# First expert layer: router weights copied to all partitions and multiplied into the gates, down products in transposed form, summed over experts in PSUM from the sixth expert on

## The chip, the cores and the metric

One core of one Trainium2 chip. The time is the device time of one execution in microseconds (us), as the median of the runs shown. TensorE (PE) multiplies, VectorE (DVE), ScalarE (ACT) and GpSimd (POOL) work on elements, SyncE (SP) issues the transfers. Each engine works through its own list of instructions in order and waits on semaphores for the others.

## The reference

A decoder of two layers over `x` of 8 sequences with 128 tokens of 128 features, in float32. Each layer has three residual steps, each on a layer norm of `x`. The change touches only the last step of the first layer, the expert layer with 16 routed and 2 shared experts:

```python
def _L0_ffn_ref(hidden_states, router_w, bias, gate_w, up_w, down_w, sh_gate_w, sh_up_w, sh_down_w):
    ...
    x = hidden_states.reshape(-1, D)
    topk_idx, tw = _route(x, router_w, bias)      # 4 of 16 experts for each token, weights scaled by 2.5
    combine = (jax.nn.one_hot(topk_idx, E, dtype=tw.dtype) * tw[..., None]).sum(1)
    h = jnp.einsum('td,edf->etf', x, gate_w)
    u = jnp.einsum('td,edf->etf', x, up_w)
    y = jnp.einsum('etf,efd->etd', jax.nn.silu(h) * u, down_w)
    routed = jnp.einsum('etd,te->td', y, combine)
    sh = jax.nn.silu(x @ sh_gate_w) * (x @ sh_up_w) @ sh_down_w
    return (routed + sh).reshape(hidden_states.shape)
```

Every expert is computed for every token; an expert that was not picked has weight 0 there. Before it stand a gated recurrence and an attention over a context, behind it the second layer (two attentions and an expert layer with 8 experts).

## The kernel before

The order of all instructions is written by hand. Each engine has its own block of code, and semaphores tie the blocks together; there is no scheduler.

The expert layer works in 36 steps, numbered `n`. A step is one expert `e` (0 and 1 are the shared pair, 2 to 17 the routed ones) and one half of the tokens, `h`: four sequences, 512 tokens. `place(n)` gives both; from step 6 on it is `(n // 2, n % 2)`, but for steps 33 and 34, which are swapped. In one step

- PE makes gate and up of the step, `gate_up` (L1183 to L1185): the transposed tokens (features on partitions) run as 512 moving columns through the weights. Numbers are kept in two float16 parts, high and low, so each product is three matmuls: 6 of 512 columns. They land in one of three pairs of PSUM banks, `GATE` and `UP`.
- ACT makes `silu` of the gate (L788).
- DVE multiplies it with up into `gated` (`gate`, L1665).
- ACT rounds that to float16, `gated_hi` (L792), and POOL subtracts for the low part, `gated_lo` (L612).
- PE makes the down product, `down` (L1317 to L1319). `gated` is the stationary side, 128 tokens at a time, the down weights the moving one: 4 x 3 matmuls of 128 columns. The result has tokens on partitions, in bank `bk4` or `bk5`.
- DVE adds it to `x_all`, times the router's weight of each token (`add_experts`, L1874): four instructions of 128 columns, one for each sequence. The weight is one number per partition.

PE runs three steps ahead: behind `down(n)` it issues `gate_up(n + 3)`. ACT's list is `silu(n)`, `gated_high(n)`, `silu(n + 1)`, and so on, with the rounding of an expert's weights (`weights_high`, L682) in every second step between the two; POOL's is `gated_low(n)`, with the weights' low part (`weights_low`, L513) ahead of it in every second step. DVE's list is `add_experts(n)`, `gate(n + 3)`. In the steps 3 to 7 DVE also computes the routing of each half of the tokens. SP loads the weights of expert `e` (192 KB) into one of three slots once those of `e - 3` are split. Behind the last step DVE starts the norm of the first two sequences for the attention that follows.

Steps 6 to 29 run in a loop of the program over `p` = 1 to 4, six steps each; the rest is written out.

## Time and profile before

| | us |
|---|---|
| median of 3 runs | 459.12 (457.78 to 460.11) |
| the profiled execution | 458.96 |
| its span, first to last instruction | 456.9 |
| busy: PE, DVE, ACT, POOL | 406.1, 353.7, 277.6, 167.9 |
| steps 3 to 35 of the expert layer | about 111 to 188 |

The page of the profile gives for each engine the busy time, and for groups of equal instructions their mean duration and the idle time before them with what ended it. A timeline lists instructions in order of time. A matmul's duration is modelled with its way through the array: what one costs in a full queue is the distance from its start to the next one's start. PEclk is the granted clock of TensorE, 1.00 being the full one.

### The profile page before, as it was taken

How to read it: one execution, taken by the hardware profiler on the slowest of the kernel's cores; microseconds unless marked ns; L12 is line 12 of the kernel's file. 1: busy time of each engine (PE TensorE's matmuls, PEld its weight loads, DVE VectorE, ACT ScalarE, POOL GpSimd, SP SyncE). 2: the span in 40 equal slices, each digit the busy share in tenths (PEclk: the TensorE clock that was granted, in tenths of full speed). 3: DMA queues.
4: the chain of work that ended last, by engine and by line, in shares of the span. 5: the costliest groups of instructions: out<-in, count | busy, mean ns of one | idle time of the engine just before them, and what ended most of it. 6: DMA issues, size and time to landing. Idle time of an engine off the chain costs nothing.

```text
span 456.9 us, 12363 instructions
## 1 busy us (share of the span) xinstructions
PE 406.1 (89%) x4726; PEld 263.3 (58%) x4726; DVE 353.7 (77%) x906; ACT 277.6 (61%) x431; POOL 167.9 (37%) x300
## 2 busy tenths in 40 slices
PE   8997888796689999879898988988899999999995
PEld 3564566554356666445666665654444476677775
DVE  4767587878688888746888988767665789799994
ACT  2514656652557777266677778456555893977772
POOL 7214341304278777543333444424432120121110
PEclk9999899987989999988899999599999999999999
DMA  8000000200011124000000000001200001111101
GB/s 273 18 2 13 24 20 19 77 2 1 17 37 52 52 65 124 2 0 14 26 27 24 24 27 24 13 19 31 72 3 1 1 2 46 48 49 46 46 3 46
DMA packets 15413, 15.88 MB, mean 35 GB/s; under 512 B 2170, under 2 KB 13826, under 8 KB 15362
## 3 DMA queue, kind: packets, MB, share of 16 engines
q1 hardware_dynamic: 15220, 15.14, 10.7%
q8 instruction: 33, 0.54, 0.5%
q14 instruction: 16, 0.13, 0.1%
q10 hardware_dynamic: 144, 0.07, 0.1%
HBM read 11.79 MB, written 0.52 MB: 27 GB/s over the span
## 4 chain that ended last, share of the span: by engine, by line
PE 52%; DVE 14%; ACT 6%; issue 2%; POOL 1%; DVEq 0%; POOLq 0%
PE sc L949 5%; PE bk L1002 5%; ACT probs L692 3%; DVE smax L1520 3%; PE bk L1369 3%; PE bk L1359 3%; PE bk L1361 3%; PE sc L1200 2%; PE sc L1202 2%; PE sc L1201 2%; PE sc L1183 2%; PE bk L1088 2%; PE sc L1184 2%; PE sc L1185 2%; PE bk L982 1%
## 5 line engine op out<-in xcount | busy, mean ns | idle before, releaser
L1520 DVE TENSOR_REDUCE smax<-sc 128x8 f32<-128x1024 f32 x64 | 77.7, 1217 | 42.6 <-PE sc L949 42.4
L692 ACT ACTIVATE probs<-sc 128x1024 f32<-128x1024 f32 x64 | 65.5, 1028 | 20.7 <-PE sc L949 20.6
L612 POOL TENSOR_TENSOR gated_lo<-gated,gated_hi 128x512 f16<-128x512 f32 x36 | 41.7, 1159 | 43.3 <-ACT gated_hi L792 42.0
L1874 DVE SCALAR_TENSOR_TENSOR x_all<-bk,comb,x_all 128x128 f32<-128x128 f32 x192 | 53.7, 342 | 2.2 <-PE bk L1369 1.3
L1002 PE MATMUL bk<-probs,v_pad 128*32 128x128 f32 x1024 | 44.1, 295 | 3.2 <-ACT qkv L698 2.7
L1946 DVE TENSOR_TENSOR p_lo<-probs,p_hi 128x1024 f16<-128x1024 f32 x32 | 38.3, 1223 | 2.7 <-ACT p_hi L835 2.2
L828 ACT ACTIVATE probs<-sc,w 128x512 f32<-128x512 f32 x56 | 35.2, 683 | 8.1 <-PE sc L1202 7.9
L711 ACT ACTIVATE qmT<-bk 128x512 f16<-128x512 f16 x32 | 19.1, 597 | 33.1 <-PE bk L986 33.1
L707 ACT ACTIVATE qkT<-bk 128x1024 f16<-128x1024 f16 x32 | 32.7, 1023 | 8.6 <-PE bk L928 8.6
L518 POOL TENSOR_TENSOR w_lo<-w,w_hi 128x1024 f16<-128x1024 f32 (+1 forms) x8 | 15.8, 1981 | 57.3 <-ACT w_hi L688 57.3
L792 ACT ACTIVATE gated_hi<-gated 128x512 f16<-128x512 f32 x36 | 22.6, 629 | 23.4 <-DVE gated L1665 23.3
L1317 PE MATMUL bk<-w_hi,gated_hi 128*128 128x128 f16 x144 | 27.0, 224 | 8.9 <-POOL gated_lo L612 5.0
L1002 PEld LDWEIGHTS bk<-probs,v_pad 128*32 128x32 f32 x1024 | 26.1, 115 | 14.5 <-issue 10.6
L949 PE MATMUL sc<-qkT 24*128 24x128 f16 (+1 forms) x512 | 26.4, 223 | 8.3 <-ACT probs L692 7.9
L949 PE MATMUL sc<-qmT,qkT 32*128 32x128 f16 x512 | 26.2, 224 | 3.5 <-DVE smax L1520 2.7
L556 POOL CAST q_stack<-qkv 128x256 f16<-128x256 f32 x16 | 6.4, 402 | 60.8 <-ACT qkv L703 24.8
L949 PEld LDWEIGHTS sc<-qkT 24*128 24x128 f16 (+1 forms) x512 | 15.4, 95 | 22.1 <-issue 18.1
L1319 PE MATMUL bk<-w_hi,gated_lo 128*128 128x128 f16 x144 | 27.0, 224 | 0.0
L1318 PE MATMUL bk<-w_lo,gated_hi 128*128 128x128 f16 x144 | 27.0, 224 | 0.0
L1359 PE MATMUL bk<-w_hi,p_hi 128*128 128x128 f16 x224 | 26.5, 219 | 0.0
L1361 PE MATMUL bk<-w_lo,p_hi 128*128 128x128 f16 x224 | 26.5, 219 | 0.0
L949 PEld LDWEIGHTS sc<-qmT,qkT 32*128 32x128 f16 x512 | 15.4, 95 | 15.3 <-issue 11.4
(278 smaller groups left out, 1080.6 us busy)
## 6 DMA issues: line engine op xcount, KB each, us to landing
w<-in_w SPq DMA_DIRECT2D x7, 514.0 KB, 3.3
w<-in_w SPq DMA_DIRECT2D x18, 192.0 KB, 2.4
num_sum<-weighted_sb SPq DMA_DIRECT2D x44, 64.0 KB, 2.1
wd<-in_wd SPq DMA_DIRECT2D x1, 644.0 KB
wg<-in_w SPq DMA_DIRECT2D x1, 514.0 KB, 5.7
x_all<-in_x SPq DMA_DIRECT2D x2, 256.0 KB, 3.6
ctxT<-in_ctx_t SPq DMA_DIRECT2D x4, 128.0 KB, 3.2
ctx_tok<-in_ctx SPq DMA_DIRECT2D x4, 128.0 KB, 2.2
```

The source lines that it names most:

```text
L612: pool.tensor_tensor(gated_lo[:, k % DEPTH, :], gated[:, k % DEPTH, :], gated_hi[:, k % DEPTH, :], ALU.subtract).then_inc(c_glo, 1)
L692: act.activation(probs[:, n % 2, half, :], sc[half][:, :], ACT.Exp, scale=HD ** -0.5).then_inc(u_exp, 1)
L707: act.activation(qkT[:, n % 3, :, :].rearrange("p a b -> p (a b)"), bk7h, ACT.Copy).then_inc(u_qkT, 1)
L828: act.activation(hid[:, k % 2, fc, :], (bank_a, bank_b, bank_c, bank_d)[fc], ACT.Gelu, bias=w1[slot][:, 1024 + fc:1025 + fc]).then_inc(f_g ...
L949: mm = pe.matmul(sc[half][:, jj * 512 + g * 128:jj * 512 + (g + 1) * 128], stationary(r, g), moving(r, g), start=not mask, stop=True, skip ...
L1002: mm = pe.matmul(WEIGHTED[32 * g:32 * g + 32, 128 * half:128 * half + 128], v_pad[:, s, 2 * g + half, 32 * jj:32 * jj + 32], probs[:, s, h ...
L1317: pe.matmul(dst, g_hi, w0_hi[slot][:, 256:384], start=first, stop=False, skip_group_check=shared)
L1359: pe.matmul(dst, hid_hi[:, h, fc, t], w1_hi[slot][:, c], start=b == 0 and fc == 0, stop=False, skip_group_check=True)
L1361: pe.matmul(dst, hid_hi[:, h, fc, t], w1_lo[slot][:, c], start=False, stop=False, skip_group_check=True)
L1520: dve.tensor_reduce(smax[:, s, 8 * half:8 * half + 8], sc[half][:, :].rearrange("p (h k) -> p h k", k=S), X, ALU.max).then_inc(u_max, 1)
L1874: op = dve.scalar_tensor_tensor(x_all[:, bb, :], (bk4, bk5)[k % 2][:, b * 128:(b + 1) * 128], w, x_all[:, bb, :], ALU.mult, ALU.add)
L1946: dve.tensor_tensor(hid_lo[:, k % 2, fc, :], hid[:, k % 2, fc, :], hid_hi[:, k % 2, fc, :], ALU.subtract).then_inc(f_lo, 1)
```

## The change

The router's weights, `comb`, have tokens on partitions. The changed kernel turns them on PE (`turn_gates`), so that an expert is one partition with 512 tokens in a row, and copies them to `gatesT` (`gates_T`, on ACT). SP then copies, for each step from 10 on (`FOLDED`), the row of that expert and half to all 128 partitions by a transfer whose source is one partition (`spread_gates`); six places, in the buffer of the attention's probabilities, hold these rows. DVE multiplies `silu` with that row in place, and the product with up into `gated` (`gate_folded`). The down product has weights as the stationary side and `gated` as the moving one (`down_folded`, 3 matmuls of 512 columns), is transposed (features on partitions) and is summed over experts in `bk4` and `bk5`, so `add_experts` is gone from step 10 on. `turn_gates(0)` stands ahead of `down(4)` and `turn_gates(1)` ahead of `down(7)` on PE, `gates_T(0)` behind `silu(5)` and `gates_T(1)` behind `gated_high(8)` on ACT; `down(6)` and `down(7)` wait for them, since the turned weights stand in the same banks. Behind the last step ACT copies the two sums to SBUF, PE turns them back (`turn_rows`, the first behind `down_folded(34)`) and DVE adds them to `x_all` (`add_rows`).

```diff
+            def spread_gates(n):
+                e, h = place(n)
+                sp.wait_ge(c_gT, h + 1)
+                if n >= FOLDED + 2 * DEPTH:
+                    sp.wait_ge(c_folded, n - 2 * DEPTH - FOLDED + 1)
+                sp.dma_start(gate_rows[:, n % (2 * DEPTH), :], gatesT[e - 2:e - 1, 512 * h:512 * h + 512].unsqueeze(1)
+                             .to_broadcast([1, 128, 512])).then_inc(ld_gates[n % (2 * DEPTH)], 16)
+            for e in range(DEPTH, E0ALL):
+                sp.wait_ge(c_whi, e - DEPTH + 1)
+                sp.wait_ge(c_wlo, e - DEPTH + 1)
+                sp.dma_start(w0[e % DEPTH][:, :], A["w0"][e]).then_inc(ld_w0[e % DEPTH], 16)
+                if 2 * e >= FOLDED:
+                    spread_gates(2 * e)
+                    spread_gates(2 * e + 1)
...
+            def gates_T(h):
+                act.wait_ge(c_gT_ps, h + 1)
+                act.activation(gatesT[:, h * 512:(h + 1) * 512], (bk4, bk5)[h][0:E0, :], ACT.Copy).then_inc(c_gT, 1)
...
+            for h in range(2):
+                act.wait_ge(c_y, 2 * E0ALL - 2 + h + (h == 1))
+                act.activation(gate_rows[:, 2 * DEPTH + h, :], (bk4, bk5)[h][:, :], ACT.Copy).then_inc(c_yT, 1)
...
+            def down_folded(n, k):
...
+                pe.wait_ge(c_ghi, n + 1)
+                pe.wait_ge(c_glo, n + 1)
+                if first:
+                    pe.wait_ge(c_acc, n - 1)
+                g_hi, g_lo = gated_hi[:, k % DEPTH, :], gated_lo[:, k % DEPTH, :]
+                pe.matmul(bank[:, :], w0_hi[slot][:, 256:384], g_hi, start=first, stop=False, skip_group_check=True)
+                pe.matmul(bank[:, :], w0_lo[slot][:, 256:384], g_hi, start=False, stop=False, skip_group_check=True)
+                pe.matmul(bank[:, :], w0_hi[slot][:, 256:384], g_lo, start=False, stop=True, skip_group_check=True)\
+                  .then_inc(c_y, 1)
+            def turn_gates(h):
+                pe.wait_ge(c_gates, h + 1)
+                pe.wait_ge(c_acc, 3 * h + 3)
+                for b in range(HALF):
+                    mm = pe.transpose((bk4, bk5)[h][0:E0, 128 * b:128 * b + 128], comb[:, E0ALL - E0:, HALF * h + b],
+                                      ident[:, :])
...
+                if k < 2:
+                    pe.wait_ge(c_gT, k + 1)
...
+                if k == 2 * DEPTH - 2:
+                    turn_rows(0)
+            turn_rows(1)
...
+            def gate_folded(n, k, count):
+                silu = silu_h[:, k % DEPTH, :]
+                dve.wait_ge(c_silu, n + 1)
+                dve.wait_ge(ld_gates[k % (2 * DEPTH)], 16 * count)
+                dve.tensor_tensor(silu, silu, gate_rows[:, k % (2 * DEPTH), :], ALU.mult).then_inc(c_folded, 1)
+                dve.wait_ge(c_folded, n - FOLDED + 1)
+                dve.tensor_tensor(gated[:, k % DEPTH, :], UP[k % DEPTH], silu, ALU.mult).then_inc(c_act, 1)
...
+            add_rows(0)
+            dve.wait_ge(c_acc, FOLDED + 1)
+            norm_stats(0, 2, LN_D)
+            norm_apply(0, 2, LN_D)
+            add_rows(1)
```

The orders of ACT (`silu(n)`, `gated_high(n)`, `silu(n + 1)`) and of POOL stay as they were.

VectorE, the last three steps and what follows them. Before (`x_all` is the residual stream, `bk` a down product, `sc` and `bk` at L1665 the up product):

```order
L1665 TENSOR_TENSOR gated<-sc,silu_h 128x512
L1874 SCALAR_TENSOR_TENSOR x_all<-bk,comb,x_all 128x128 x4
L1665 TENSOR_TENSOR gated<-bk,silu_h 128x512
L1874 SCALAR_TENSOR_TENSOR x_all<-bk,comb,x_all 128x128 x4
L1416 BN_STATS stats<-x_all 128x6 x2
L1421 BN_AGGR mv<-stats 128x2 x2
```

The same place of the changed kernel (`probs` holds the spread row of router weights):

```order
L1761 TENSOR_TENSOR silu_h<-silu_h,probs 128x512
L1763 TENSOR_TENSOR gated<-bk,silu_h 128x512
L2034 TENSOR_TENSOR x_all<-sc,x_all 128x512
L1500 BN_STATS stats<-x_all 128x6 x2
L1505 BN_AGGR mv<-stats 128x2 x2
L1517 TENSOR_SCALAR xn<-x_all,mv,rstd 128x128 x2
```

The four additions of a step are gone, one multiplication stands between `silu` and `gated` of the same step, and the norm of the first two sequences waits for the sum that is turned back.

SyncE, the loads of expert weights (`w_0` to `w_2`, one slot each). Before, a loop:

```order
L428 UNCONDITIONAL_BRANCH
L432 ISA [waits c_wlo,c_whi]
L432 DMA w_0<-in_w 128x384
L430 REGISTER_ALU
L432 DMA w_1<-in_w 128x384
L432 DMA w_2<-in_w 128x384
L428 COMPARE_AND_BRANCH
```

Now, from the first load of the expert layer's loop on (`gatesT` has one expert on each partition):

```order
L448 DMA w_0<-in_w 128x384 [waits c_wlo,c_whi]
L448 DMA w_1<-in_w 128x384 [waits c_wlo,c_whi]
L448 DMA w_2<-in_w 128x384 [waits c_wlo,c_whi]
L442 DMA probs<-gatesT 128x1x512 [waits c_gT] x2
L448 DMA w_0<-in_w 128x384 [waits c_wlo,c_whi]
L442 DMA probs<-gatesT 128x1x512 [waits c_gT] x2
L448 DMA w_1<-in_w 128x384 [waits c_wlo,c_whi]
```

From expert 5 on two transfers of a router row (256 KB each) follow each load, in the same queue; the load of expert 6 now stands behind the two for steps 10 and 11.

## Rows read from the trace of the kernel before

**Rows 1.** Busy time by stretch (start:end, length, busy per engine, PEclk, DMA share, GB/s)

```profile
117.00:132.00 15.00, 10.21 (x73) 5.61 (x72) 11.63 (x47) 7.13 (x13) 6.80 (x7) 0.89 0.09 27
148.00:164.00 16.00, 16.00 (x147) 10.16 (x145) 14.09 (x42) 11.31 (x20) 12.88 (x14) 1.00 0.17 49
```

**Rows 2.** Timeline of PE, one step (start, duration, engine, line, operation)

```profile
148.72 0.22 PE L1317 MATMUL bk<-w_hi,gated_hi 128*128 128x128 f16 x1
...
149.39 0.38 PE L1183 MATMUL sc<-xT_hi,w_hi 128*128 128x512 f16 x1
...
150.68 0.22 PE L1317 MATMUL bk<-w_hi,gated_hi 128*128 128x128 f16 x1
```

**Rows 3.** Timeline of ACT, the same step

```profile
148.92 0.60 ACT L788 ACTIVATE silu_h<-bk 128x512 f32<-128x512 f32 x1
150.27 0.63 ACT L792 ACTIVATE gated_hi<-gated 128x512 f16<-128x512 f32 x1 [0.76 <-DVE gated L1665]
150.88 0.60 ACT L788 ACTIVATE silu_h<-sc 128x512 f32<-128x512 f32 x1
```

**Rows 4.** Timeline of DVE, the same step

```profile
149.54 0.69 DVE L1665 TENSOR_TENSOR gated<-bk,silu_h 128x512 f32<-128x512 f32 x1 [0.24 <-ACT silu_h L788]
150.15 1.12 DVE L1874 SCALAR_TENSOR_TENSOR x_all<-bk,comb,x_all 128x128 f32<-128x128 f32 x4
```

**Rows 5.** Timeline of POOL, the same step

```profile
150.98 1.16 POOL L612 TENSOR_TENSOR gated_lo<-gated,gated_hi 128x512 f16<-128x512 f32 x1 [0.78 <-ACT gated_hi L792]
152.10 0.92 POOL L513 TENSOR_TENSOR w_lo<-w,w_hi 128x384 f16<-128x384 f32 x1
```

**Rows 6.** DVE groups by shape (busy, mean ns of one, idle before)

```profile
L1476 DVE TENSOR_TENSOR cand<-cand,wg 128x512 f32<-128x512 f32 x2 | 1.4, 677 | 0.0
```

**Rows 7.** Timeline of DVE during the routing

```profile
106.75 1.07 DVE L1738 TENSOR_TENSOR cmp_b<-cmp_b,small 128x64 f32<-128x64 f32 x1
107.85 0.22 DVE L1739 TENSOR_TENSOR cmp_a<-cmp_a,cmp_b 128x64 f32<-128x64 f32 x1
...
117.50 0.72 DVE L1717 TENSOR_SCALAR sg<-sg 128x64 f32<-128x64 f32 x1
...
120.89 0.22 DVE L1738 TENSOR_TENSOR cmp_b<-cmp_b,small 128x64 f32<-128x64 f32 x1
```

**Rows 8.** Timeline of POOL, the same stretch

```profile
106.58 1.15 POOL L612 TENSOR_TENSOR gated_lo<-gated,gated_hi 128x512 f16<-128x512 f32 x1 [1.29 <-issue]
...
117.02 1.15 POOL L612 TENSOR_TENSOR gated_lo<-gated,gated_hi 128x512 f16<-128x512 f32 x1 [7.32 <-ACT gated_hi L792]
118.13 0.92 POOL L513 TENSOR_TENSOR w_lo<-w,w_hi 128x384 f16<-128x384 f32 x1
```

**Rows 9.** DMA: the opening loads, 1 to 11 us, in 40 slices (GB/s)

```profile
GB/s 0 0 0 119 90 59 223 324 334 348 342 338 310 276 259 346 327 378 314 376 384 339 394 371 373 382 370 383 408 416 375 317 304 178 238 332 363 354 387 389
```

**Rows 10.** DMA issues of the page: count, KB each, us to landing

```profile
w<-in_w SPq DMA_DIRECT2D x18, 192.0 KB, 2.4
```

**Rows 11.** Timeline of ACT, steps 8 and 10

```profile
132.73 0.63 ACT L792 ACTIVATE gated_hi<-gated 128x512 f16<-128x512 f32 x1 [0.35 <-DVE gated L1665]
...
135.16 0.60 ACT L788 ACTIVATE silu_h<-sc 128x512 f32<-128x512 f32 x1
```

**Rows 12.** Instructions of L1388 (ns min/median/max, first and last start)

```profile
L1388 PE MATMUL bk<-ident,gates x8: 272/272/273, 388.1 to 388.8; 128*8 128x128 f32 x8
```

**Rows 13.** Timeline of ACT, the last step

```profile
185.64 0.63 ACT L792 ACTIVATE gated_hi<-gated 128x512 f16<-128x512 f32 x1 [0.76 <-DVE gated L1665]
```

**Rows 14.** Timeline of DVE behind the last step

```profile
186.79 0.49 DVE L1416 BATCH_NORM_STATS2 stats<-x_all 128x6 f32<-128x128 f32 x2
...
188.93 0.60 DVE L1433 TENSOR_SCALAR xn<-x_all,mv,rstd 128x128 f32<-128x128 f32 x2 [0.24 <-POOL rstd L482]
```

**Rows 15.** Timeline of PE behind the last step

```profile
188.27 1.67 PE L1044 MATMUL sc<-ident_h 128*128 128x512 f16 x7
189.78 0.38 PE L869 MATMUL bk<-ident,xn 128*128 128x128 f32 x2
```

More of the change, by code:

```diff
@@ L262, in program @@
             sem("c_" + n) for n in ("whi", "wlo", "gu", "silu", "act", "ghi", "glo", "y", "acc"))
+        c_gates, c_gT_ps, c_gT, c_folded, c_yT, c_rows = (
+            sem("c_" + n) for n in ("gates", "gT_ps", "gT", "folded", "yT", "rows"))
+        ld_gates = [sem(f"ld_gates_{k}") for k in range(2 * DEPTH)]
         f_whi, f_wlo, f_h, f_gelu, f_hi_d, f_hi_a, f_lo, f_y, f_acc = (
@@ L804, in _ @@
             weights_high(DEPTH, 2, 0)
-            for k in range(4, 2 * DEPTH):
-                silu(k, k)
-                gated_high(k, k)
-            with act.Fori(1, E0ALL // DEPTH - 1) as p:
+            def gates_T(h):
+                act.wait_ge(c_gT_ps, h + 1)
+                act.activation(gatesT[:, h * 512:(h + 1) * 512], (bk4, bk5)[h][0:E0, :], ACT.Copy).then_inc(c_gT, 1)
+            silu(4, 4)
+            gated_high(4, 4)
+            silu(5, 5)
+            gates_T(0)
+            gated_high(5, 5)
+            for k in range(2 * DEPTH):
+                silu(2 * DEPTH + k, k)
+                if k % 2 == 0:
+                    weights_high(DEPTH + k // 2 + 1, 2 + (k // 2 + 1) // DEPTH, (k // 2 + 1) % DEPTH)
+                gated_high(2 * DEPTH + k, k)
+                if k == 2:
+                    gates_T(1)
+            with act.Fori(2, E0ALL // DEPTH - 1) as p:
                 for k in range(2 * DEPTH):
@@ L959, in scores @@
                     pe.wait_ge(x_done, 2)
+                if n == UNITS_D and half == 0:
+                    pe.wait_ge(c_acc, FOLDED + 2)
                 if p.kind == "given":
@@ L1320, in down, with turn_rows @@
                 mm.then_inc(c_y, 1)
+            def down_folded(n, k):
+                slot = slot_c(place(n)[0]) if isinstance(n, int) else k // 2 % DEPTH
+                bank = (bk4, bk5)[place(n)[1] if isinstance(n, int) else k % 2]
+                first = isinstance(n, int) and n < FOLDED + 2
+                pe.wait_ge(c_ghi, n + 1)
[13 more added lines that the diff above has]
+                                      ident[:, :])
+                mm.then_inc(c_gT_ps, 1)
+            def turn_rows(h):
+                pe.wait_ge(c_yT, h + 1)
+                for b in range(HALF):
+                    mm = pe.transpose((bank_a, bank_b)[h][:, 128 * b:128 * b + 128],
+                                      gate_rows[:, 2 * DEPTH + h, 128 * b:128 * b + 128], ident[:, :])
+                mm.then_inc(c_rows, 1)
             gate_up(1, 1, 1)
@@ L1329, in _ @@
             for k in range(2 * DEPTH):
+                if k == 4:
+                    turn_gates(0)
                 if k >= 2:
@@ L1332, in _ @@
                 gate_up((k + 3) // 2, k + 3, (k + 3) % (2 * DEPTH))
-            with pe.Fori(1, E0ALL // DEPTH - 1) as p:
+            for k in range(2 * DEPTH):
+                n = 2 * DEPTH + k
+                if k == 1:
+                    turn_gates(1)
+                if k < 2:
+                    pe.wait_ge(c_gT, k + 1)
+                if n < FOLDED:
+                    down(n, k)
+                else:
+                    down_folded(n, k)
+                gate_up((n + 3) // 2, n + 3, (k + 3) % (2 * DEPTH))
+            with pe.Fori(2, E0ALL // DEPTH - 1) as p:
                 for k in range(2 * DEPTH):
-                    down(2 * DEPTH * p + k, k)
+                    down_folded(2 * DEPTH * p + k, k)
                     gate_up(DEPTH * p + (k + 3) // 2, 2 * DEPTH * p + k + 3, (k + 3) % (2 * DEPTH))
@@ L1338, in _ @@
             for k in range(2 * DEPTH):
-                down(last + k, k)
+                down_folded(last + k, k)
                 if k < DEPTH:
                     gate_up((last + k + 3) // 2, last + k + 3, k + 3)
+                if k == 2 * DEPTH - 2:
+                    turn_rows(0)
+            turn_rows(1)
             attention_de(stage)
@@ L1666, in gate, with loads @@
                    .then_inc(c_act, 1)
+            def loads(n):
+                return (n - FOLDED) // (2 * DEPTH) + 1
+            def gate_folded(n, k, count):
[5 more added lines that the diff above has]
+                dve.tensor_tensor(gated[:, k % DEPTH, :], UP[k % DEPTH], silu, ALU.mult).then_inc(c_act, 1)
             def low_part(ffn, h):
```

54 lines of the change are left out of this document (27 added, 27 removed).

## The prediction

> **What bounds the kernel now.** I read three views in this order. First the busy times by stretch: in the middle of the expert layer PE is busy without a gap at the full clock, DVE 88%, ACT and POOL below that [rows 1]. PE looks like the bound, and the change takes work from DVE, so the question is whether something else is as tight. Second, the timelines of one step. PE begins a down product at 148.72 and the next at 150.68: 1.96 us a step, of which the 12 matmuls of 128 columns take 0.67 and the 6 of 512 columns 1.29, or 0.215 each [rows 2]. ACT begins `silu` at 148.92 and again at 150.88, also 1.96 [rows 3]. DVE begins `gate` at 149.54, ACT `gated_hi` at 150.27 [rows 3, 4]. So the chain is: `silu` to `gate` 0.62, `gate` to `gated_hi` 0.73, `gated_hi` to the next `silu` 0.61; the sum is 1.96. Because ACT's list has `gated_high(n)` ahead of `silu(n + 1)`, this is a ring: it can't turn faster, however far ahead PE is. The waits written in the rows say the same: DVE idle for `silu`, ACT idle for `gated`. Two limits of 1.96 us lie on each other, PE and the ring of ACT and DVE, and DVE's additions (1.12 us a step, [rows 4]) stand in neither: they are done while DVE would wait. Third, POOL: `gated_lo` starts 0.10 us behind each `silu` (150.98 against 150.88) and runs 1.16, with a 0.92 us operation right behind it in each second step [rows 3, 5].
>
> The sums are made against the profiled execution: 458.96 us, a span of 456.9 and 2.06 outside it. It stands 0.16 under the median of the runs, so it needs no correction.
>
> **The change part by part.**
>
> *Down product.* 12 matmuls of 128 columns (0.67) become 3 of 512 (3 x 0.215 = 0.645): PE's step is 1.94 instead of 1.96. 26 steps (10 to 35) would give 0.6 us, if PE were alone.
>
> *The additions.* They leave DVE from step 10 on, 26 x 1.12 = 29 us of busy time. They are covered by the ring's waits, so I count nothing for them.
>
> *The fold.* One DVE instruction, 128x512 float32, both inputs in SBUF, in place, now stands in the ring between `silu` and `gate`. The same shape and place of operands takes 0.68 [rows 6]. `gate` waits for its semaphore, and from the end of one such instruction to the start of the next are 0.03 (107.82 to 107.85, [rows 7]). Alone that is a ring of 1.96 + 0.71 = 2.67 us. But a DVE instruction of this kind doesn't run beside a POOL one: the product `cmp_b`, 0.22 long at 120.89 with POOL idle, took 1.07 at 106.75, when `gated_lo` had begun at 106.58, and ended 0.09 behind it [rows 7, 8]. `gate` has an input in PSUM and keeps its 0.69. In the new ring `gated_lo` of the step before begins 0.10 behind `silu` and ends at 1.26, and the fold is ready at 0.62, so it is blocked every time. Of `cmp_b`'s 0.22 some 0.13 had passed by the release; the fold then needs 0.68 - 0.13 = 0.55 more: 1.26 + 0.55 = 1.81, 0.03 to `gate`, 0.73 to `gated_hi`, 0.61 to `silu`: 3.18 us a step. POOL's weight operation queues behind `gated_lo`. At 117.50 a DVE instruction waited on the same pair, and it ended at 118.22, 0.05 behind the first, while the second had begun at 118.13 [rows 7, 8]: DVE's turn came between them, so I add nothing. Ends: 2.67 with no block, 3.18 + 0.92 / 2 = 3.64 if POOL's second went first. I take 3.18.
>
> *Turning the weights.* 4 transposes for each half; 8 of nearly the same shape start within 0.8 us, 0.1 each [rows 12]. The first half falls where PE idles in steps 3 to 5 (busy 10.2 of 15 us, [rows 1]): nothing. The second: `gates_T(1)` stands behind `gated_high(8)`, which ends at 133.36 [rows 11], and reads 512 columns of PSUM, 0.60 as `silu` does: 133.96. `silu(9)` and `down(7)` wait for it; `down(7)`, `gate_up(10)` and 0.16 to `silu` bring `silu(10)` to 133.96 + 0.67 + 1.29 + 0.16 = 136.1 instead of 135.16 [rows 11]. Cost 1.0 us (0.6 to 1.6).
>
> *The copies of router rows.* 26 transfers of 128 x 2048 B = 262,144 B. All 128 reads of one transfer come from one partition. No row shows such a source, so it is bound from both sides. Below: sixteen DMA engines abreast, each at the pace of the densest slice of the opening loads, 416 GB/s / 16 = 26 GB/s [rows 9]: 0.63 us, and 1.9 fixed (a 192 KB load lands in 2.4, [rows 10], of which 0.5 is data). At 2.5 us each, and six places deep, they would be hidden behind any ring above. Above: the reads of one partition follow one another, as if one engine made them: 262,144 B / 26 GB/s = 10.1 us; at the pace of the loads in this stage (49 GB/s in a 0.17 share of 16 engines is 18 GB/s each, [rows 1]) 14.6. The ends are far apart. What decides is whether a partition can feed sixteen engines at once. In all rows above each engine has partitions of its own, and 26 GB/s is then what one stream carries; nothing shows one partition giving more than one stream. I take one stream at the pace of the densest row, 10.1 us.
>
> The Trainium skill (SBUF — State Buffer, "Door 1: The DMA port swizzle") states that groups of eight partitions share one port to the DMA engines, of 27.2 GB/s. By it I estimate 9.6 us a copy, and 653 us for the kernel instead of the forecast below. The same page ("The DMA setup-cost knee") has a rule that speaks for the other end: a transfer over all partitions costs 2 us and its bytes at 436 GB/s, 2.6 us here; by it the copies are hidden and the sum is the first rival's. No row here shows which of the two holds for a source of one partition.
>
> With 10.1 us the copies set the pace, not the ring. The one for step 10 goes out once the first half is turned, before 125, and lands in time. The one for step 11 is issued when `gates_T(1)` is done, 134.1, and lands at 134.1 + 1.9 + 10.1 = 146.1; the 24 after it follow in the queue, 24 x 10.1 = 242.4: 388.5. The weight loads stand between them in the same queue, and each comes before it holds up a copy. Behind the last: fold 0.68, 0.03, `gate` 0.73, `gated_hi` 0.63: 390.6, against 186.27 before [rows 13]. That is + 204.3, and it holds the 1.0 of the turned weights.
>
> *The end.* Before, the first two sequences were summed early; their statistics began at 186.79, their norm was written by 189.53, and PE, which ran 7 filling matmuls at 188.27, transposed it at 189.78 [rows 14, 15], 3.5 behind the last `gated_hi`. Now, behind `gated_hi(35)`: copy 0.65, 4 transposes 0.6, `add_rows` 0.7, then the same 2.9 to the norm: 4.9. Cost + 1.4 us (1 to 2.5, since PE's clock may be low there).
>
> *SP's order.* The load of expert 6 now stands behind the copy for step 11. It is used at step 10 by `weights_high`. With fast copies it lands by 138 and the rounding fits beside the fold; with slow ones the wait lies inside the copies' time. Nothing. The attention's inputs and the second layer's weights are issued behind the last copy and used a hundred us later.
>
> **Sum:** 458.96 + 204.3 + 1.4 = 664.7, so 665 us, 1.45 times the time before.
>
> **Rivals.**
>
> *The copies are quick, the ring decides.* From `silu(10)` at 136.1, 25 x 3.18 = 79.5 and 3.20 to the end of `gated_hi(35)`: 218.8, + 32.6 against 186.27, + 1.4: 493 us. For it: the ring is read off rows, and no row shows a slow transfer. Against: sixteen readers of one partition. Chance 0.25. Its variants: no block by POOL, 2.67 a step, 480; POOL's second operation first, 3.64 in the mean, 505. Together 0.05.
>
> *The copies pass at some half of that pace*, two streams from one partition: 5.05 us each, 134.1 + 1.9 + 25 x 5.05 + 2.1 = 264.4, + 78.1 + 1.4: 538. Chance 0.10.
>
> *Not slower.* If ACT had its next `silu` done before it needed `gated`, the ring would not exist, DVE would be left with 1.4 us a step and PE's 1.94 would set the pace: - 0.6, + 1.0, + 1.4 gives 460.8, within 0.5%. It turns on one point, the place of `gated_high(n)` ahead of `silu(n + 1)`; the waits in rows 3 and 4 speak against it, as does any copy over 1.94 us. Chance 0.03.
>
> *TensorE's clock.* In the stretch where PE was busy 68% of the time the granted clock was 0.89 [rows 1], so part of it ran at 1.2 GHz instead of 2.4. At that level a step of PE is twice 1.94, 3.9 us: below 10.1, so nothing in the forecast; in the first rival, with PE busy 61%, up to 0.7 us for each step at the low level, some 5 us if a third of them are. It widens that rival, no more. Remaining 0.01 for anything else.
>
> **How the numbers follow.** Forecast 0.56 (its own range 640 to 690, copies of 9.1 to 11.1 us), two streams 0.10, the ring 0.30, not slower 0.03, rest 0.01. A change under 0.5% (2.3 us) can't be told from none. Slower 0.96; same 0.025; faster 0.015. The range that holds 8 in 10 must take in both the ring and the slow copies: 486 to 690. It leaves out the unblocked ring, copies at the 14.6 us end, and the other side.
>
> **What would show it.** Right: the expert layer's steps some 20 us for each pair; DVE's idle time before the fold put down to the DMA; the DMA rate at 26 GB/s in that stretch; PE at the low clock for most of it. The ring instead: ACT's `silu` every 3.2 us, the fold's mean near 1.2 us, no wait for DMA. Wrong altogether: `silu` still every 1.96 us, or `gated` idle for nothing. The tail is right if the first transposes of the attention come 4.9 us behind the last `gated_hi`.

## The result: 648 us, and the profile after

The changed kernel takes 647.94 us in the median of 4 runs (646.26 to 652.6), the kernel before 459.09 on the same chip (457.78 to 460.11). The ratio is 1.416, with a 95% interval of 1.408 to 1.423. The prediction said 665 us and a range of 486 to 690. The profiled execution took 652.6 us, with a span of 650.6: it stands 4.7 above the median, and sums against a trace are made with it. Some executions of a kernel run a per cent or so longer at a lower granted clock: medians below are of all executions, ratios leave these out.

Busy times and slices of the page of the changed kernel (busy us, share of the span and instructions; tenths of each of 40 slices; GB/s; the queues; the chain):

```profile
PE 439.8 (68%) x4508; PEld 261.3 (40%) x4508; DVE 359.0 (55%) x830; ACT 277.5 (43%) x435; POOL 167.5 (26%) x300
...
PE   9988887753432313333320578899988889999997
...
PEclk9999998987665776766565768999969999999999
DMA  6000010378998999999899810000001100012111
...
q1 hardware_dynamic: 18964, 21.96, 40.2%
...
DMA w<-in_w 31%; PE sc L985 4%; DMA probs<-gatesT 3%; PE bk L1040 3%; ACT probs L710 2%; DVE smax L1604 2%; PE bk L1453 2%; PE bk L1443 2%; PE bk L1445 2%; PE sc L1236 2%; PE sc L1237 2%; PE sc L1238 2%; SPq L442 2%; PE bk L1124 1%; PE sc L974 1%
```

Work didn't grow: PE has 34 us more, mostly since half its clock is gone where it waits (the same matmuls are 406.9 us in `no_fold_2` below, which keeps its clock), and DVE 5 more. From slice 8 to 22 every engine is mostly idle and the DMA is not. That is the expert layer. The same by stretch, and the end of the stage (columns as in [rows 1]):

```profile
150.00:370.00 220.00, 72.79 (x217) 25.74 (x214) 44.10 (x52) 31.27 (x59) 37.26 (x35) 0.66 0.90 37
370.00:386.00 16.00, 9.26 (x30) 4.79 (x30) 4.02 (x10) 2.10 (x5) 2.10 (x3) 0.52 0.42 104
```

Where [rows 1] had PE at 16.00 of 16.00 and a DMA share of 0.17, PE is now busy a third of the time at a granted clock of 0.66, and the sixteen DMA engines are 90% busy with 37 GB/s between them. Busy and slow at once points to transfers that are held up, not to many bytes. The waits in 130 to 385 us (us in total, times, longest), and the issues of the page (KB each, median us to landing):

```profile
ACT w_hi L700 <- DMA w<-in_w: 166.1, 12, 17.8
POOL w_lo L531 <- ACT w_hi L700: 164.5, 12, 17.3
DVE silu_h L1761 <- ACT silu_h L806: 127.1, 14, 17.0
...
DVE silu_h L1761 <- DMA probs<-gatesT: 60.1, 12, 6.9
```

```profile
probs<-gatesT SPq DMA_DIRECT2D x26, 256.0 KB, 22.8
w<-in_w SPq DMA_DIRECT2D x18, 192.0 KB, 21.4
```

A load of expert weights that landed in 2.4 us [rows 10] now needs 21.4, and it is this load, not the copy of the router's row, that most of the chain names (31% against 3%). It moves no more bytes than before; it stands in the queue behind the two copies of the expert before.

Two of SyncE's issues show the pace. They are 19.4 us apart, a pair of steps, where two steps were 3.9 us:

```profile
171.65 10.20 SPq L442 DMA_DIRECT2D probs<-gatesT  x2
181.94 8.99 SPq L448 DMA_DIRECT2D w<-in_w  x1
191.03 10.20 SPq L442 DMA_DIRECT2D probs<-gatesT  x2
```

And the sum by the trace: the copies from step 11 on run from the first packet at 136.47 to the last at 373.26, 25 of them, 9.47 us each. The last `gated_hi` ends at 375.81 against 186.27 [rows 13]: + 189.5. The first transposes of the attention start 7.51 behind it (383.32) instead of 3.51: + 4.0. 458.96 + 189.5 + 4.0 + 0.1 elsewhere = 652.6.

### The profile page after: what moved, and what is told of

Same layout as the page of the kernel before. It is cut to its first block, busy times and chain, and to the rows that moved or that the text cites. A ratio compares the mean times of both kernels' runs of the same rounds, so it can differ in the third digit from the quotient of the medians.

```text
span 650.6 us, 11727 instructions
## 1 busy us (share of the span) xinstructions
PE 439.8 (68%) x4508; PEld 261.3 (40%) x4508; DVE 359.0 (55%) x830; ACT 277.5 (43%) x435; POOL 167.5 (26%) x300
## 4 chain that ended last, share of the span: by engine, by line
DMA 34%; PE 30%; DVE 10%; ACT 4%; SPq 2%; issue 2%; POOL 1%; DVEq 0%; POOLq 0%
DMA w<-in_w 31%; PE sc L985 4%; DMA probs<-gatesT 3%; PE bk L1040 3%; ACT probs L710 2%; DVE smax L1604 2%; PE bk L1453 2%; PE bk L1443 2%; PE bk L1445 2%; PE sc L1236 2%; PE sc L1237 2%; PE sc L1238 2%; SPq L442 2%; PE bk L1124 1%; PE sc L974 1%
## 5 line engine op out<-in xcount | busy, mean ns | idle before, releaser
L1761 DVE TENSOR_TENSOR silu_h<-silu_h,probs 128x512 f32<-128x512 f32 x26 | 29.4, 1131 | 187.3 <-ACT silu_h L806 127.1
L1219 PE MATMUL sc<-xT_hi,w_hi 128*128 128x512 f16 x48 | 24.3, 507 | 102.1 <-POOL w_lo L531 101.6
L700 ACT ACTIVATE w_hi<-w 128x384 f16<-128x384 f32 x18 | 9.3, 519 | 166.1 <-DMA w<-in_w 166.1
L531 POOL TENSOR_TENSOR w_lo<-w,w_hi 128x384 f16<-128x384 f32 x18 | 16.4, 914 | 164.5 <-ACT w_hi L700 164.5
L1219 PEld LDWEIGHTS sc<-xT_hi,w_hi 128*128 128x128 f16 x48 | 5.7, 119 | 113.6 <-POOL w_lo L531 105.8
L1219 PE MATMUL bk<-xT_hi,w_hi 128*128 128x512 f16 x24 | 11.8, 490 | 50.9 <-POOL w_lo L531 50.9
L1040 PE MATMUL bk<-probs,v_pad 128*32 128x128 f32 x1024 | 43.5, 292 | 3.2 <-ACT qkv L716 2.7
L1973 DVE SCALAR_TENSOR_TENSOR x_all<-bk,comb,x_all 128x128 f32<-128x128 f32 x88 | 24.7, 343 | 2.0 <-PE bk L1453 1.3
## 6 DMA issues: line engine op xcount, KB each, us to landing
w<-in_w SPq DMA_DIRECT2D x18, 192.0 KB, 21.4
```

Source lines behind the costliest of these rows:

```text
L1040: mm = pe.matmul(WEIGHTED[32 * g:32 * g + 32, 128 * half:128 * half + 128], v_pad[:, s, 2 * g + half, 32 * jj:32 * jj + 32], probs[:, s, h ...
L1219: pe.matmul(bank, w0_hi[slot][:, c], xT_hi[:, t], start=True, stop=False)
L1761: dve.tensor_tensor(silu, silu, gate_rows[:, k % (2 * DEPTH), :], ALU.mult).then_inc(c_folded, 1)
```

## The experiments

Theory P: a copy is slow because all its reads leave SBUF by the way of one partition; ring, fold and the rest do as the prediction's rows say. Rivals: the form of the transfer is slow from any source; the weight loads set the pace; the number of packets does.

**Sources apart from the kernel** (`sources`). Ten transfers behind the last store of the kernel before, one at a time:

```diff
+            src = x_all[:, 0:4, :].rearrange("p b d -> p (b d)")
...
+            def part(at, step, count):
+                return src[at:at + step * (count - 1) + 1:step, :].unsqueeze(1).to_broadcast([count, 128 // count, 512])
+            trials = [part(5, 1, 1), part(5, 1, 1), part(0, 1, 2), part(0, 1, 8), part(0, 8, 2), part(0, 16, 8),
+                      part(0, 8, 16), src, A["x"][0, 0:4, :].rearrange("a d -> (a d)").partition_broadcast(128)]
...
```

> The kernel before, with ten transfers of 128 rows x 2048 B (the last one 64 rows) appended behind the last store, one after the other, all into the buffer of the attention's probabilities; only their sources differ. Port theory: what is scarce is the way out of a group of eight partitions, about 28 GB/s (256 KB in 9.4 us, the pace that the changed kernel's trace shows). Then source one partition, twice: about 11 us each from issue to landing (9.4 and some 1.9 fixed); two adjacent partitions, and eight adjacent ones of one group: 11 too; two partitions that are eight apart: 6.6; eight that are sixteen apart: 3.1; sixteen that are eight apart: under 3; each row from its own partition: under 3; one row of HBM: under 3; one partition to 64 rows: 6.6. Theory of the single partition (each partition has a stream of its own, as the prediction put it): the same but for two adjacent 6.6 and eight adjacent 3.1. Theory of the form (a transfer from SBUF to SBUF is slow whatever its source): 11 for all but HBM.

Busy time by stretch, each inside one transfer; the last two columns, DMA share and GB/s, are those to read. In order: partition 5; 0 and 1; 0 to 7; 0 and 8; eight that are sixteen apart; sixteen that are eight apart; each its own; a row of HBM.

```profile
458.10:467.60 9.50, 0.00 (x0) 0.00 (x0) 0.00 (x0) 0.00 (x0) 0.00 (x0) 0.50 0.84 27
480.50:491.00 10.50, 0.00 (x0) 0.00 (x0) 0.00 (x0) 0.00 (x0) 0.00 (x0) 0.50 0.12 25
493.00:498.00 5.00, 0.00 (x0) 0.00 (x0) 0.00 (x0) 0.00 (x0) 0.00 (x0) 0.50 0.45 49
499.70:504.70 5.00, 0.00 (x0) 0.00 (x0) 0.00 (x0) 0.00 (x0) 0.00 (x0) 0.50 0.13 51
506.60:508.90 2.30, 0.00 (x0) 0.00 (x0) 0.00 (x0) 0.00 (x0) 0.00 (x0) 0.50 0.47 96
510.90:512.10 1.20, 0.00 (x0) 0.00 (x0) 0.00 (x0) 0.00 (x0) 0.00 (x0) 0.50 0.91 193
513.80:514.50 0.70, 0.00 (x0) 0.00 (x0) 0.00 (x0) 0.00 (x0) 0.00 (x0) 0.50 0.93 351
516.00:517.40 1.40, 0.00 (x0) 0.00 (x0) 0.00 (x0) 0.00 (x0) 0.00 (x0) 0.50 0.48 170
```

From first to last packet they took 9.63 (twice the same), 10.73, 5.31, 5.15, 2.74, 1.46, 0.83 and 1.73 us; partition 5 to 64 rows, 4.81. So one partition gives 262,144 B / 9.63 us = 27.2 GB/s, and to half as many rows it takes half the time. The form is not what is slow: as many rows of the same length take 0.83 us from 128 partitions, and 1.46 with each of sixteen partitions repeated eight times. Of the expectation's two theories of the way out, neither has the map right. 0 and 1 share one way out, 0 and 8 don't, and 0 to 7 have two, not one and not eight. The second thing in these rows is the share: it tells how many engines worked. From one partition it was all sixteen, the median packet held for 1.08 us; a source of two partitions used two engines (0.12), one of eight used eight. The two engines held a packet for 0.159 us from 0 and 1 and for 0.084 from 0 and 8: with the same number of engines, a shared way doubles the time. 2048 B in 0.084 us are 24 GB/s for one engine, and 0 and 8 had two engines' worth.

**The map** (`sources_2`), the same with other sources:

```diff
+            trials = [part(0, 32, 2), part(0, 64, 2), part(0, 1, 4), part(0, 4, 4), part(0, 4, 8), part(0, 4, 32),
+                      part(0, 1, 16)]
...
```

> As sources: the kernel before with transfers of 128 rows x 2048 B behind the last store. The first run of this kind showed two things at once: how many packets are under way together (16 for a source of one partition, else as many as the source has partitions, up to 16) and how many streams of 27.2 GB/s the source's partitions can give. Theory from its six sources: four adjacent partitions share one way out, the next four have another, partitions 32 further have the same again, 64 further another. Then from first to last packet: partitions 0 and 32: 10.7 us as 0 and 1 had; 0 and 64: 5.2; 0 to 3: about 9.7, four packets under way at 0.30; 0, 4, 8, 12: 2.7, four packets at 0.08; eight that are four apart (0 to 28): 1.4 or less; 32 that are four apart: under 1; 0 to 15: 16 packets over four ways, 2.5. If partitions 32 further are on another way: 0 and 32 take 5.2. Then partition 5 and partition 9, both issued at once in one queue: 19 us if a queue's transfers follow each other, 10 if they run abreast. Last the same two in two queues: 10 us together if the way out is the limit, 19 if there is one limit for all.

In order: 0 and 32; 0 and 64; 0 to 3; 0, 4, 8, 12; 0 to 15; then partitions 5 and 9 in one queue, and in two queues.

```profile
460.40:470.90 10.50, 0.00 (x0) 0.00 (x0) 0.00 (x0) 0.00 (x0) 0.00 (x0) 0.50 0.12 24
472.60:477.50 4.90, 0.00 (x0) 0.00 (x0) 0.00 (x0) 0.00 (x0) 0.00 (x0) 0.50 0.13 51
479.50:489.80 10.30, 0.00 (x0) 0.00 (x0) 0.00 (x0) 0.00 (x0) 0.00 (x0) 0.50 0.23 25
491.60:494.10 2.50, 0.00 (x0) 0.00 (x0) 0.00 (x0) 0.00 (x0) 0.00 (x0) 0.50 0.26 98
...
502.30:504.70 2.40, 0.00 (x0) 0.00 (x0) 0.00 (x0) 0.00 (x0) 0.00 (x0) 0.50 0.87 97
506.60:523.00 16.40, 0.00 (x0) 0.00 (x0) 0.00 (x0) 0.00 (x0) 0.00 (x0) 0.50 0.81 31
524.90:541.30 16.40, 0.00 (x0) 0.00 (x0) 0.00 (x0) 0.00 (x0) 0.00 (x0) 0.50 0.81 31
```

They took 10.73, 5.14, 10.56, 2.76 and 2.72 us: every source that the map of the expectation puts on one way out has 24 to 25 GB/s, and 0 to 15 have four ways' worth. Eight that are four apart needed 1.68 and 32 of them 0.84. The last two trials went past both numbers of the expectation: two copies from different ways take 16.8 us together, in one queue or in two, neither 19.3 nor 10. A second queue buys nothing. Why it is 16.8 is not settled: the median packet is held for 1.08 us here too, as if most engines stood at the same way most of the time, but no run here separates that from other reasons.

The Trainium skill (SBUF — State Buffer, "Door 1: The DMA port swizzle") has this map: a port serves eight partitions, four adjacent ones and the four that are 32 further. The traces agree with it in every source tried, and with its 27.2 GB/s a port (27.2 from partition 5, 24 to 25 where two or four engines share a way).

**Rows from HBM** (`bounce`):

```diff
+                if n < FOLDED + 2:
+                    sp.dma_start(A["rows"][:, 512 * h:512 * h + 512], gatesT[:, 512 * h:512 * h + 512])\
+                      .then_inc(ld_rows[h], 16)
+                    sp.wait_ge(ld_rows[h], 16)
...
-                sp.dma_start(gate_rows[:, n % (2 * DEPTH), :], gatesT[e - 2:e - 1, 512 * h:512 * h + 512].unsqueeze(1)
+                sp.dma_start(gate_rows[:, n % (2 * DEPTH), :], A["rows"][e - 2, 512 * h:512 * h + 512].partition_broadcast(128))
...
```

> The changed kernel, with the turned weights written to HBM once for each half and the rows copied from there, so that no source is an SBUF partition. If only the source made the copies slow: they land in under 3 us and the ring decides. The prediction's ring with POOL's block is 3.18 us a step: silu of step 10 at 137.5 as in the changed kernel's trace, + 25 x 3.18 + 3.2 = 220.2, against 186.3 before is + 33.9, + 1.4 to 3 for the end: 494 to 496 us, fold 1.2 in the mean, PE's waits put down to POOL. Ring without the block: 2.67 a step, 481 to 483 us. If transfers of this form are slow from any source, 640 or more.

496.49 us (495.48 to 500.44), ratio 1.092 (1.085 to 1.099); the kernel before had 456.3 on this chip, so ratios compare better than times. One change of the source takes some 150 us off. Copies land in 3.2 us. Now the ring can be seen; one step on ACT, DVE and POOL:

```profile
165.72 0.58 ACT L810 ACTIVATE silu_h<-sc 128x512 f32<-128x512 f32 x1
165.89 1.15 POOL L634 TENSOR_TENSOR gated_lo<-gated,gated_hi 128x512 f16<-128x512 f32 x1 [0.70 <-ACT gated_hi L814]
166.33 1.26 DVE L1765 TENSOR_TENSOR silu_h<-silu_h,probs 128x512 f32<-128x512 f32 x1 [1.18 <-ACT silu_h L810]
...
167.63 0.69 DVE L1767 TENSOR_TENSOR gated<-sc,silu_h 128x512 f32<-128x512 f32 x1
...
168.35 0.63 ACT L814 ACTIVATE gated_hi<-gated 128x512 f16<-128x512 f32 x1 [2.05 <-DVE gated L1767]
...
168.89 0.58 ACT L810 ACTIVATE silu_h<-bk 128x512 f32<-128x512 f32 x1
```

`silu` to fold 0.61, fold to `gate` 1.30, `gate` to `gated_hi` 0.72, to the next `silu` 0.54: 3.17 us. The fold runs from 166.33 to 167.59; `gated_lo` ended at 167.04, 0.55 before it.

**The source on eight partitions** (`replicas`): VectorE writes the weights eight times side by side, the transposes put each row on partitions `e - 2 + 16 r`.

```diff
-                sp.dma_start(gate_rows[:, n % (2 * DEPTH), :], gatesT[e - 2:e - 1, 512 * h:512 * h + 512].unsqueeze(1)
-                             .to_broadcast([1, 128, 512])).then_inc(ld_gates[n % (2 * DEPTH)], 16)
+                sp.dma_start(gate_rows[:, n % (2 * DEPTH), :], gatesT[e - 2:e - 2 + 113:16, 512 * h:512 * h + 512].unsqueeze(1)
+                             .to_broadcast([8, 16, 512])).then_inc(ld_gates[n % (2 * DEPTH)], 16)
...
```

> The changed kernel with each turned row standing on eight partitions, sixteen apart (VectorE writes the weights of a half eight times side by side ahead of the transposes, 0.7 us a half); each copy reads 16 of its 128 rows from each of the eight. Source and target are SBUF, packets 2048 B as before. Port theory and theory of the single partition: copies of about 3 us, then as with the rows from HBM, 492 to 497 us. Theory of the form: as the changed kernel, 640 to 655 us.

497.11 us (494.29 to 502.86), ratio 1.089 (1.084 to 1.095), as with HBM. A transfer from SBUF to SBUF in packets of 2048 B isn't slow; one partition as its source is. The rounding of expert 6's weights waits for its load here too, though no row goes to HBM:

```profile
141.19 0.52 ACT L700 ACTIVATE w_hi<-w 128x384 f16<-128x384 f32 x1 [2.38 <-DMA w<-in_w]
```

**Half the bytes** (`half_rows`): turned weights and rows in float16, 128 packets of 1024 B.

```diff
-                dve.tensor_tensor(silu, silu, gate_rows[:, k % (2 * DEPTH), :], ALU.mult).then_inc(c_folded, 1)
+                dve.tensor_tensor(silu, silu, half_row(k % (2 * DEPTH)), ALU.mult).then_inc(c_folded, 1)
...
```

> The changed kernel with the turned weights and the spread rows in float16, so that a copy has 128 packets of 1024 B instead of 2048 B from one partition; the fold reads float32 and float16. If bytes out of the partition's port set the pace: 131,072 B / 27.2 GB/s = 4.8 us a copy, last landing at 136.5 + 25 x 4.8 = 256.5, + 2.5 to gated_hi: 259, + 72.7 against before, + 3.8 for the end: 530 to 537 us. If it is the number of packets: as the changed kernel, 640 to 650.

539.68 us in one run. The first copy took 4.81 us from first to last packet, and `silu` of steps 12 to 30 came every 4.69 us in the mean instead of 9.49. The last `gated_hi` ended at 259.9 against 259 forecast. The time is over the expected 530 to 537: the transposes start 7.52 behind it, and from there to the end are 270.2 us, 3 more than in the changed kernel. It is bytes, not packets.

**The weight loads in a queue of their own** (`weights_aside`), on ScalarE:

```diff
+            def load(e, slot):
+                act.wait_ge(c_whi, e - DEPTH + 1)
+                act.wait_ge(c_wlo, e - DEPTH + 1)
+                act.dma_start(w0[slot][:, :], A["w0"][e] if isinstance(e, int) else
+                              A["w0"][bass.ds(e, 1)].rearrange("a d n -> (a d) n")).then_inc(ld_w0[slot], 16)
...
```

> The changed kernel with the loads of experts 6 to 17 issued by ScalarE in a queue of its own, ahead of its rounding of expert e - 2, and so no longer behind the copies in SyncE's queue. Copies' pace theory: ScalarE's 166 us of waiting for weights lie inside the copies' time; the copies still follow each other at 9.4 us, and the waits move to the fold: 640 to 650 us, at most the 0.5 us of data of each load better. If the wait for the weights is what sets the pace (the copies could run ahead, six places deep, but for it): 600 us or less. If the loads now share the engines with the copies and these lose by it: over 655.

641.13 us (639.26 to 643.79), ratio 1.396 (1.389 to 1.403) against 1.416. The waits in 130 to 376 us:

```profile
DVE silu_h L1771 <- DMA probs<-gatesT: 188.7, 25, 8.5
```

ACT's 166 us of waiting for weights are gone, and the fold waits 188.7 for the copies instead. The wait changes its name and its place, and 7 us of 189 go (most of them at three places in the queue, told below). The name of the longest wait was a true one, since `weights_high(e + 1)` stands ahead of `gated_high(2e)` and its load is queued behind both copies of expert `e`; but the pace was the copies'.

**POOL's part shrunk** (`small_low`), on top of `bounce`; from step 6 on 510 of the 512 columns of the low part are left out:

```diff
+                c = slice(0, 512 if isinstance(n, int) and n < 2 * DEPTH else 2)
...
```

> As bounce, but from step 6 on POOL subtracts only the first two columns of gated's low part (the other columns keep older values; that part of the computation is left out). POOL's operation shrinks from 1.16 us to 0.1 or so, its operation on the weights in every second step stays. Theory of the block (a VectorE instruction with both inputs in SBUF doesn't run beside a POOL one): the fold is back at 0.69 and the step at 2.67 us: silu of step 10 at 136, + 25 x 2.67 + 2.7 = 205.4, + 19.1 against before, + 1.4 to 3.8: 479 to 482 us; where the weights' operation of POOL now falls on the fold, some steps longer by up to 0.5. If the fold's 1.26 us is its own time in this place, the step stays at 3.17 and the time at 496.

480.6 us in one run. DVE by line, of this kernel and of `bounce` (busy, mean ns of one):

```profile
L1766 DVE TENSOR_TENSOR silu_h<-silu_h,probs 128x512 f32<-128x512 f32 x26 | 18.0, 692 | 31.0 <-ACT silu_h L811 31.0
```

```profile
L1765 DVE TENSOR_TENSOR silu_h<-silu_h,probs 128x512 f32<-128x512 f32 x26 | 32.1, 1233 | 30.0 <-ACT silu_h L810 29.8
```

The same instruction takes 692 ns or 1233 in the mean, by what POOL does meanwhile. The step is 2.65 us instead of 3.17 (steps 12 to 30). The rounding's `w_lo` never met the fold.

**The fold off the ring** (`bounce_up`), the whole computation kept:

```diff
-                dve.tensor_tensor(silu, silu, gate_rows[:, k % (2 * DEPTH), :], ALU.mult).then_inc(c_folded, 1)
+                up = UP[k % DEPTH]
+                dve.wait_ge(c_gu, n + 1)
...
+                dve.tensor_tensor(up, up, gate_rows[:, k % (2 * DEPTH), :], ALU.mult).then_inc(c_folded, 1)
+                dve.wait_ge(c_silu, n + 1)
...
```

> The rows copied from HBM as in bounce, and the router's row multiplied into the up product, in place in PSUM, while silu is still being made, rather than into silu behind it. The same number of VectorE instructions, but the multiplication stands off the ring. Ring theory: silu to gated 0.62, gated to gated_hi 0.73, to the next silu 0.61 is 1.96 again, VectorE is busy 1.4 of it, PE's 1.94 sets the pace: silu of step 10 at 136, + 25 x 1.95 + 2.0 = 186.8 against 186.3, + 1.4 for the end at the full clock (3.8 if the clock is low there): 460 to 463 us. If VectorE's work in the stage is what counts and not where it stands (2 x 0.69 and POOL's block on both), the step stays at 3.17 and the time at 496. If POOL also holds up an instruction with an operand in PSUM: 2.5 us a step or more, over 475.

466.43 us (462.87 to 466.95), ratio 1.014 (1.010 to 1.019): 30 us less than `bounce` with the same count of instructions. The timeline of DVE, ACT and POOL:

```profile
162.53 0.92 POOL L535 TENSOR_TENSOR w_lo<-w,w_hi 128x384 f16<-128x384 f32 x1
...
163.12 0.70 DVE L1765 TENSOR_TENSOR sc<-sc,probs 128x512 f32<-128x512 f32 x1 [0.49 <-PE sc L1225]
163.21 0.58 ACT L810 ACTIVATE silu_h<-sc 128x512 f32<-128x512 f32 x1
...
163.40 1.16 POOL L634 TENSOR_TENSOR gated_lo<-gated,gated_hi 128x512 f16<-128x512 f32 x1
...
163.91 0.69 DVE L1768 TENSOR_TENSOR gated<-sc,silu_h 128x512 f32<-128x512 f32 x1
...
165.17 0.58 ACT L810 ACTIVATE silu_h<-sc 128x512 f32<-128x512 f32 x1
```

The fold, now with an input in PSUM, takes 0.70 although POOL works all the while, and overlaps `silu`. From one `silu` to the next are 1.96 us (163.21 to 165.17), as many as in the kernel before (0.70 to `gate`, 0.72 to `gated_hi`, 0.54 to `silu`); the mean of steps 12 to 30 is 2.015, since the first of them are late. These first steps are also why it missed 460 to 463: `silu(14)` stands 4.1 us further behind `silu(10)` than it did before. The load of expert 6 stands in the queue behind the copy for step 11, which waits for the turned weights, as it did in `replicas` (ACT's timeline, step 10).

```profile
140.71 0.52 ACT L704 ACTIVATE w_hi<-w 128x384 f16<-128x384 f32 x1 [2.61 <-DMA w<-in_w]
```

**No copies, no fold** (`no_fold`, and `no_fold_2`, the same in more runs). The router's weights are left out from step 10 on, and the experts summed unweighted:

```diff
-                if 2 * e >= FOLDED:
-                    spread_gates(2 * e)
-                    spread_gates(2 * e + 1)
...
+                gate(n, k)
```

> The changed kernel without the copies of router rows and without the multiplication by them: from step 10 on the experts are summed unweighted (that part of the computation is left out). The turned weights, the down products in the new form, the sum in PSUM and the turning back stay. If the fold and its copies are all that costs, the ring is back at 1.96 us: silu of step 10 at 137.5, + 25 x 1.96 + 2.0 = 188.5 against 186.3, + 1.4 for the end, - 0: 461 to 463 us. If the new form of the down product or the sum in PSUM costs something by itself (PE waiting for a bank, a lower clock), 2.1 us a step or more and over 466. If taking 29 us of additions off VectorE pays by itself, below 459.

> The same kernel as no_fold (the multiplication by the router's weights is left out from step 10 on), timed in more rounds. What is to be told apart: by its trace the stage and its end cost 2.6 us against before (1.0 for the turned weights, 0.2 of the steps, 1.4 for the end), and the steps before the stage began 4.4 us later in its profiled execution than in that of before. If that lateness is chance, the ratio comes down to 1.006 and the third step starts at 114 to 116 us; if the kernel really starts the layer later, the ratio stays at 1.013 or more and the start at 117 us or later.

463.95 us at a ratio of 1.016 (1.009 to 1.023) the first time, 460.53 at 1.0007 (0.996 to 1.005) in 12 runs. `silu(3)` began at 118.69 us in the first profiled execution and at 114.09 in the second, of one and the same kernel (114.26 in the kernel before, 115.64 in the changed one): most of the first time's excess arose before the stage, and not by the change. The stage by stretch and ACT's and PE's timeline, of `no_fold_2`:

```profile
148.00:164.00 16.00, 16.00 (x76) 7.25 (x75) 5.69 (x9) 11.59 (x22) 13.03 (x13) 1.00 0.17 49
```

```profile
135.97 0.60 ACT L803 ACTIVATE silu_h<-sc 128x512 f32<-128x512 f32 x1 [0.37 <-PE sc L1218]
...
185.93 0.63 ACT L807 ACTIVATE gated_hi<-gated 128x512 f16<-128x512 f32 x1 [0.76 <-DVE gated L1746]
...
191.44 0.38 PE L902 MATMUL bk<-ident,xn 128*128 128x128 f32 x2
```

DVE is busy 5.69 of 16 us where it had 14.09 [rows 1], and the kernel isn't faster. PE is at 16.00 as before. The step is 1.943 us, `gated_hi(35)` ends at 186.56 and the transposes start 4.88 behind it.

## Why the prediction was right, and where it was off

*The additions.* Right. 29 us of VectorE's work bought nothing: `no_fold_2` has none of it from step 10 on, nor the fold, and its ratio is 1.0007 (0.996 to 1.005); the rival "not slower" had 460.8, a ratio of 1.004, for a kernel without the ring's growth.

*What bounds the kernel.* Off in one point. The prediction said that the ring can't turn faster than 1.96 us. In `no_fold_2` the same instructions stand between one `silu` and the next, and the step is 1.943. In `bounce` 0.54 was enough from `gated_hi` to the next `silu`: with it the ring of before comes to 0.62 + 0.73 + 0.54 = 1.89. The 0.61 read off the rows had some 0.07 of waiting for PE in it. So PE alone set the 1.96 of before, and the ring had that little to spare; the change made the ring the longer one by far.

*The down product.* Right: 1.943 us a step in `no_fold_2` against the forecast's 1.94.

*The fold.* The ring was forecast at 3.18 and is 3.17 in `bounce`; without the block 2.67 forecast, 2.65 measured. That the ring fits to 0.01 is in part luck, as its parts were off and cancelled: the fold took 1.16 to 1.26 in all but two steps, 1.23 in the mean, not 1.19, and `gated_hi` to `silu` is 0.54, not 0.61. The case that POOL's second operation goes first (3.64) didn't come.

*Turning the weights.* Cost 1.0: `silu(10)` stands 21.9 behind `silu(3)` in the changed kernel and stood 20.9 behind it before. The 136.1 forecast for `silu(10)` missed 137.53 by the 1.4 us that the stage as a whole began later (`silu(3)` at 115.64, not 114.26); in `no_fold_2` it was 135.97.

*The copies.* That one partition as the source holds the copies up was right, and the size was off: the term "10.1 us, one stream at the pace of the densest row" measured 9.47 in the kernel and 9.63 alone. Over 25 copies that is 15.8 us. Less 0.5 for a first packet that came later than forecast and 0.45 for the way from the last packet to `gated_hi` (2.55, not 2.1), it is the 14.8 by which the last `gated_hi` came ahead of the 390.6 forecast. The prediction took the limit for that of a stream as one DMA engine makes it, and its 26 GB/s is a sixteenth of what all engines moved in [rows 9]. It is the way out of the partition: all sixteen engines work, and halving the number of rows or of bytes halves the time. That 26 lies so near 27.2 counts as luck as far as the runs show, since none of them ties the one figure to the other. With the Trainium skill's 27.2 GB/s (the same section) the prediction had an estimate of 9.6 us and 653 us. The traces agree with the first (9.63 alone, 9.47 in the kernel); the second is near the 652.6 by errors that cancel, 4 us too many for the copies and 2.6 too few for the end. The same page's "The DMA setup-cost knee" gave an estimate of 2.6 us; that is near the 3.2 to landing in `bounce`, where no partition is the source, and far from a copy out of one partition.

In the kernel the copies were a little quicker than alone, since four adjacent partitions share a way: where the expert's number moves on to the next four, two copies of different ways run abreast. First packets of the copies in `weights_aside`, in us (step 20 is the first whose source is partition 8):

```
step          19      20      21      22      23
first packet  213.05  221.32  227.74  237.37  247.05
```

From 19 to 21 are 14.7 us, from 21 to 23 19.3, which is twice the 9.63. Shorter ones stand at steps 12 and 28 (partitions 4 and 12: 16.6 and 12.2 for two copies) and nowhere else. Together these six copies take 43.5 us here and 52.4 in the changed kernel, where a load of weights stands in the queue between the two at each place; the other copies take 9.65 and 9.67 each. So what a queue of their own for the loads gained is nearly all at these three places.

The signs that the prediction named: 37 GB/s in that stretch, not 26, of which the copies are 27 (two in 19.4 us) and the loads 10; and a granted clock of 0.66, which is the low level, 1.2 GHz, for two thirds of the time, as said.

*The weight loads.* "Each comes before it holds up a copy" was right, and it missed the other direction: the copies hold up the loads. The prediction wanted DVE's idle time put down to the DMA; 60 us of it were, and 127 to `silu`, which waited behind 166 us of ACT's wait for weights. For the time it made 7 us.

*SP's order, expert 6.* Counted nothing, and with slow copies that holds. With quick ones it doesn't: 2.61 us of wait in `bounce_up`, 2.50 in `bounce`, 2.38 in `replicas`. The prediction saw the load land by 138; it landed at 139.1 in `bounce`, whose `silu(10)` at 136.00 is the forecast's, and at 140.7 in `bounce_up`, whose stage began 1.5 later.

*The end.* Mis-sized, and beyond its bounds: + 1.4 (1 to 2.5) forecast, + 4.0 measured. With the copies' 14.8 the other way, this makes the 12.1 between 664.7 and 652.6. The work is as told, since in `no_fold_2` it was 4.88 to the transposes against 4.9 forecast. The rest is TensorE's clock. It was at 0.52 in 370 to 386 us, and in `bounce` at 0.50 too, with the transposes 7.41 behind the last `gated_hi`. The seven filling matmuls show it: 1.67 us in [rows 15] and in `no_fold_2`, and here

```profile
380.34 3.19 PE L1082 MATMUL sc<-ident_h 128*128 128x512 f16 x7
380.48 0.60 DVE L1517 TENSOR_SCALAR xn<-x_all,mv,rstd 128x128 f32<-128x128 f32 x2 [1.25 <-POOL rstd L500]
...
383.32 0.63 PE L905 MATMUL bk<-ident,xn 128*128 128x128 f32 x2
```

The norm `xn` is written at 381.08, 0.45 later behind `gated_hi` than in `no_fold_2`, and the transposes of it stand in PE's list behind the fillers and start 2.24 later still. Before them PE had idled on the copies. In `bounce` it had idled on the ring, and there the granted clock was 1.00 from 148 to 216 us and 0.62 in 216 to 219, where PE had a gap of 2.4 us; the 5 us that the prediction allowed for a low clock in the ring didn't come.

*The rivals.* The ring's 493 us came out as 496.5 when the copies were made quick: + 0.8 up to the last `gated_hi` (219.65 against 218.8) and + 2.5 at the end (7.41 against 4.9) in the profiled execution. "Two streams from one partition" (538) exists only with half the bytes.

## What to carry over

A broadcast inside SBUF from one partition costs its bytes at 27.2 GB/s, here 9.6 us for 256 KB, against 0.83 us for as many rows from all partitions; put the source in HBM or on partitions with different ways out, as many as the pace asks for (eight partitions, 2.74 us alone, were enough here). In a ring of engines ask of each new instruction whether it can be done to the operand that is early: folding the same row into the up product instead of `silu` took the step from 3.17 to 1.96 us. Work taken off an engine that waits bought nothing here, though it was 29 us; and a wait's name tells who came last, not who sets the pace.
